# Sixteen matmuls of the last expert moved into the exponentials of the second attention, and the weighted values two steps behind in one bank

## The chip, the core and the metric

The kernel runs on one core of a Trainium2 chip. The metric is the time of one execution in microseconds (us). The engines are TensorE (PE; its weight loads are shown apart as PEld), VectorE (DVE), ScalarE (ACT), GpSimd (POOL) and SyncE (SP), which issues DMAs here.

## What is computed

Eight sequences of 512 tokens with 128 channels go through two layers of attention, each followed by a mixture of experts. Each of the four parts is put between two layer norms:

```python
x = x + _layernorm(_L0_attn_ref(_layernorm(x), Wq, Wk, Wv, Wo))     # 16 heads of 64, 4 key heads, rope, causal
x = x + _layernorm(_L0_ffn_ref(_layernorm(x), ...))                 # 8 routed experts (top 2) and a shared one
x = x + _layernorm(_L1_attn_ref(_layernorm(x), w_Q, w_K, w_V))      # 16 heads of 8, no mask
x = x + _layernorm(_L1_ffn_ref(_layernorm(x), ...))                 # 4 experts, top 2 of them

# the experts of the first layer, all of them for every token
acc = acc + we[:, None] * _ffn(xf, w1, b1, w2, b2)                  # _ffn: gelu(x @ w1.T + b1) @ w2.T + b2
# the second attention
scores = jnp.einsum('bhtd,bhsd->bhts', q, k) / jnp.sqrt(HD)
attn = jnp.einsum('bhts,bhsd->bhtd', jax.nn.softmax(scores, axis=-1), v)
```

Everything is float32.

## The kernel before

Each engine has its own program, written out by hand, and semaphores join them. The four parts of a sequence are called a (first attention), b (first experts), c (second attention) and d (second experts). They overlap across sequences: for i from 1 to 6 a round has `phase_b(i, i - 1)`, the experts b of sequence i together with attention c of sequence i-1; then `c_out(i - 1)`; then `phase_a(i + 1, "d", i - 1)`, the first attention of the next sequence beside the experts d; then a `bridge`. The same pairing stands once more behind the rounds (b of sequence 7 with c of sequence 6), and `phase_end` pairs d of sequence 6 with c of sequence 7. So there are eight second attentions, six of them in rounds.

Within `phase_b` the experts come as pieces: ("up", e, f) is one 128x512 matmul of expert e (L672) whose result ScalarE turns by gelu into `hid` (L904); ("down", e, t) is four 128x128 matmuls for one block of 128 tokens (L680), and after the fourth block VectorE adds the expert to `acc`, weighted by its gate (L1242). `interleave` sets their order between the sixteen steps of the maxima of attention c (matmuls L603, reduction L1136). Behind the last maxima stand, on TensorE: two down pieces of expert 7, a transposition of the maxima (L612, "turn"; ScalarE copies it to `mrow`, L966), the other two down pieces of expert 7, the four of expert 8, and then `c_main`, the attention itself.

`c_main` has 16 steps y. TensorE issues in step y the scores w = 2y and 2y+1, each as two matmuls L627 and two L631 (the second subtracts the maxima) into a pair of PSUM banks, 2(w mod 3) and the next one; so scores w wait until exponential w-3 has left its pair (semaphore `c_exp`). ScalarE takes the exponential of 128x1024 scores at once (L894) into `pt1`, a ring of 4 slots. Then TensorE issues the weighted values y-1 (four matmuls L643 with 9 columns each, which read exponentials 2y-2 and 2y-1). Four of these fill one bank, 6 and 7 by turns; VectorE copies it to `zt` (L1149, four copies, hg = 0 to 3). In step 16 the four transposes L445 of the next sequence's normalised input stand ahead of the last weighted values. `c_out` transposes `zt` (L662) after the fourth copy, and all that follows hangs on it.

VectorE does in `phase_b`: the accumulations of experts 7 and 8, `b_out` (statistics of `acc`, a root on GpSimd by `norm_scale("bo")`, scaling, residual), then the four copies, with the next sequence's statistics behind the second (L1022, L1026) and its scaling behind the third (L1043). Down pieces write bank 7, those of the last expert bank 6.

A float32 matmul stands twice in the trace (two passes), one of the type float32r (L627, L631, L603) once.

Of the kernel before, what the change touches and what calls it, by code (L numbers as in the profile page):

```python
# [7 lines left out]
ACT = mybir.ActivationFunctionType  # L8
F32 = mybir.dt.float32
F32R = mybir.dt.float32r  # L10
# [3 lines left out]
P = 128  # L14
NSEQ, T, C = 8, 512, 128
NB = T // P
# [3 lines left out]
H1, D1 = 16, 8  # L20
E0, E1 = 8, 4
# [10 lines left out]
SC1 = float(D1) ** -0.5  # L32
# [5 lines left out]
YBANK, YLAST = 7, 6  # L38
SBANK = 3
QKBANK, VBANK = 0, 2  # L40
GROUPS = 4
HQ = H1 // GROUPS
QUADS = NB * H1 // GROUPS
STACKS = (((0, 0), (1, 0), (2, 0)), ((3, 0), (0, 1), (1, 1)), ((2, 1), (3, 1)))
# [22 lines left out]
    return [p for p in pieces if p not in after], after  # L67


def interleave(n):  # L70


    pieces = expert_pieces(n)
    head, body, tail = pieces[:NF], pieces[NF:-2 * NB], pieces[-2 * NB:]
    order, used = list(head), 0
    for u, gap in enumerate((NF, NB - 1, 0)):
        order.append(("stack", u, 0))
        order += body[used:used + gap]
        used += gap
    while ("bias", 0, 0) not in body[:used]:  # L80
        order.append(body[used])
        used += 1
    rest, at = body[used:], 0
    for v in range(QUADS):
        order.append(("max", v, 0))
        while at < len(rest) * (v + 1) // QUADS:
            order.append(rest[at])
            at += 1
    return order + [("split", 0, 0)] + tail[:NB // 2] + [("turn", 0, 0)] + tail[NB // 2:]


def sandwich_kernel(nc, io):
    with ExitStack() as ctx:
# [28 lines left out]
        ps = ctx.enter_context(nc.psum_tensor("ps", [P, 8, 512], F32))  # L122
# [25 lines left out]

        r_q = region(32)
        qs = nc.alloc_sbuf_tensor_at("qs", [P, H0, T], F32R, offset=r_q[0])  # L150
        pt1 = sub(r_q, "pt1", [P, 4, 2, T])
        zt = sub(r_q, "zt", [P, 4, T])
        chi, clo = sub(r_q, "chi", [P, 2, T], F32R), sub(r_q, "clo", [P, 2, T], F32R)
        r_k = region(16)
        ks1 = nc.alloc_sbuf_tensor_at("ks1", [P, KV0, T], F32R, offset=r_k[0])
        ks2 = nc.alloc_sbuf_tensor_at("ks2", [P, KV0, T], F32R, offset=r_k[0] + 8192)
# [96 lines left out]
        def y_bank(k, b, e):  # L253

            n = FFN[k]["n"]
            parted = k == "d" and b < NSEQ - 2
            return YLAST if e == n - 1 or parted and e == n - 2 else YBANK


# [56 lines left out]
        def _(pool):  # L316
# [95 lines left out]
            bridge(1, None)  # L412
            for i in range(1, NSEQ - 1):
                c_residual(i - 1)
                norm_scale("bo", i)
                norm_scale("ai", i + 1)
                norm_scale("co", i - 1)
                phase_a(i + 1, "d", i - 1, i)
                bridge(i + 1, i - 1)
# [19 lines left out]
        def _(pe):  # L439
# [176 lines left out]
            def c_main(b, k, n, following):  # L616


                def scores(w):
                    hg, kb, gp = w // 8, (w // 2) % 4, w % 2  # L620
                    if w >= 3:
                        pe.wait_ge(c_exp, 32 * b + w - 2)
                    if w == 0:
                        pe.wait_ge(c_mrow, b + 1)
                    for g in range(2):
                        rows = slice(64 * gp + 32 * g, 64 * gp + 32 * g + 32)
                        pe.matmul(ps[:, 2 * (w % 3) + g, :], kst[rows, hg, kb * P:kb * P + P], qst[rows, hg, :],  # L627
                                  start=True, stop=False)
                    for g in range(2):
                        rows = slice(64 * gp + 32 * g, 64 * gp + 32 * g + 32)  # L630
                        last = pe.matmul(ps[:, 2 * (w % 3) + g, :], turn[rows, hg, :], mrow[rows, :],  # L631
                                         start=False, stop=True)
                    last.then_inc(c_s2, 1)

                def weighted_values(y):
                    hg, kb = y // 4, y % 4
                    pe.wait_ge(c_exp, 32 * b + 2 * y + 2)
                    if kb == 0 and hg == 0:
                        pe.wait_ge(f_acc[k], FFN[k]["n"] * n + FFN[k]["n"])
                    if kb == 0 and hg >= 2:  # L640
                        pe.wait_ge(c_z, 4 * b + hg - 1)
                    for g in range(4):
                        last = pe.matmul(ps[32 * g:32 * g + D1 + 1, 6 + hg % 2, :], vs[:, kb, 4 * hg + g, :],  # L643
                                         pt1[:, (2 * y + g // 2) % 4, g % 2, :],
                                         start=(kb == 0), stop=(kb == NB - 1), skip_group_check=True)
                    last.then_inc(c_pv, 1)

                for y in range(16 + 1):
                    if y < 16:
                        scores(2 * y)  # L650
                        scores(2 * y + 1)
                    if y == 16 and following is not None:
                        pe.wait_ge(c_exp, 32 * b + 30)
                        to_channels(*following)
                    if y >= 1:
                        weighted_values(y - 1)

            def c_out(b):
                pe.wait_ge(c_z, 4 * b + 4)
# [92 lines left out]

            def experts_and_attention(k, b, c, done, following):

                for what, e, m in interleave(FFN[k]["n"])[done:]:
                    if what == "stack":
                        c_stacks(c, e)
                    elif what == "max":
                        c_max_scores(k, b, c, e)
                    elif what == "turn":  # L760
                        c_turn(c)
                    elif what != "split":
                        piece(k, b, what, e, m)
                c_main(c, k, b, following)
# [67 lines left out]
        def _(act):  # L832
# [55 lines left out]
            def c_main(b):  # L888
                for w in range(32):
                    act.wait_ge(c_s2, 32 * b + w + 1)  # L890
                    if w >= 4:
                        act.wait_ge(c_pv, 16 * b + (w - 4) // 2 + 1)
                    bank = 2 * (w % 3)
                    act.activation(pt1[:, w % 4], ps[:, bank:bank + 2, :], ACT.Exp, scale=SC1).then_inc(c_exp, 1)  # L894

            def piece(k, b, what, e, m):
                g = FFN[k]
# [62 lines left out]

            def experts_and_attention(k, b, c):

                for what, e, m in interleave(FFN[k]["n"]):
                    if what == "turn":
                        act.wait_ge(c_mt_ps, c + 1)
                        act.activation(mrow[:], ps[:, SBANK, :], ACT.Copy).then_inc(c_mrow, 1)  # L966
                    elif what == "stack" and e < 2:
                        act.wait_ge(c_stack_ps, len(STACKS) * c + e + 1)
                        for bank, (hq, keys) in enumerate(STACKS[e]):
                            act.activation((kst if keys else qst)[:, hq, :], ps[:, bank, :],  # L970
                                           ACT.Copy).then_inc(c_kst if keys else c_qst, 1)
                    elif what in ("up", "weights"):
                        piece(k, b, what, e, m)
                c_main(c)
# [31 lines left out]
        def _(dve):  # L1006
            CH = {"a": 2 + 4, "b": 2 + 16 + 4, "c": 2 + 1, "z": 1 + 4, "d": 2 + 15 + 4}
            done = {}
# [133 lines left out]
                dve.tensor_tensor(nmw[:, :, :, 1:2 * HQ:2], nm1[:], nmw[:, :, :, 0:2 * HQ:2].bitcast(F32),  # L1142
                                  ALU.subtract).then_inc(c_nmp, 1)

            def c_main(b, k, n):

                for hg in range(4):
                    dve.wait_ge(c_pv, 16 * b + 4 * hg + 4)
                    dve.tensor_copy(zt[:, hg, :], ps[:, 6 + hg % 2, :]).then_inc(c_z, 1)  # L1149
                    if k is not None and hg == 1:  # L1150
                        norm_in_stats(k, n)
                    if k is not None and hg == 2:
                        norm_in_scale(k, n)

            def c_out(b):
                dve.wait_ge(c_zt, b + 1)
# [137 lines left out]

            def experts_and_attention(k, b, c):

                for what, e, m in interleave(FFN[k]["n"]):
                    if what == "stack" and e == 2:
                        c_stack(c, e)
                    elif what == "max":  # L1300
                        c_max(c, e)
                    elif what == "split":
                        c_max_split(c)
                    elif what in ("bias", "down"):
                        piece(k, b, what, e, m)
# [22 lines left out]
            def phase_b(b, c, k, n):  # L1328

                experts_and_attention("b", b, c)  # L1330
                b_out(b)
                c_main(c, k, n)

            dve.memset(rt["comb"][:, :, E0:E0 + 1], 1.0).then_inc(s_comb1, 1)
            dve.wait_ge(s_comb1, 1)
# [82 lines left out]
```

## Time and profile before

| | |
|---|---|
| median of 3 runs | 2127.8 us (2127.43 to 2131.44) |
| the profiled execution | 2131.31 us, its span 2129.3 us |
| mean granted clock of TensorE | 0.955 of 2.4 GHz |
| busy share | PE 91%, DVE 60%, ACT 53%, POOL 13% |
| exponentials of the second attention (L894) | 256, 239.7 us busy |

The span runs from the first instruction to the last. Busy shares are means over stages with different limits: in the stage that the change touches ScalarE is busy almost without a break, and in the stage ahead of it TensorE is.

### The profile page before, as it was taken

Reading aid. Unit: us, or ns where it says so; the run is one execution under the profiler, and the core shown is the slowest. Engines: PE = TensorE matmul, PEld = TensorE weight load, DVE = VectorE, ACT = ScalarE, POOL = GpSimd, SP = SyncE. Lnnn points to the kernel's source line nnn. Section 1 sums busy time; section 2 is a strip of 40 time slices with the busy share of each in tenths; the row PEclk is TensorE's granted clock in tenths of the full one; section 3 lists DMA queues with packets and bytes.
Section 4 is the critical chain, followed back from the end, with each engine's and each line's share of the span. In section 5 each row is a group of like instructions: output and inputs, shape, how many; then the busy total and the mean of one; then the engine's idle time right before and its main releaser. Section 6 shows DMA issues by size and latency. Waiting matters only on the chain.

```text
span 2129.3 us, 31893 instructions
## 1 busy us (share of the span) xinstructions
PE 1931.9 (91%) x12224; PEld 1213.5 (57%) x12224; DVE 1282.5 (60%) x3097; ACT 1129.3 (53%) x2126; POOL 268.8 (13%) x401
## 2 busy tenths in 40 slices
PE   3979999989998899989999899998999889998787
PEld 2656766456664666636665466645666456663334
DVE  4762666458573685646765576646857368563633
ACT  1734654637536574366645565363753657436162
POOL 4021010030101201021010301003010120101001
PEclk7999999999999999999999999999999999999698
DMA  5616000043000600007000250004300060000000
GB/s 163 232 39 185 1 6 1 1 125 93 11 1 1 198 21 11 1 22 196 1 11 1 80 139 6 6 1 129 90 11 1 1 198 21 6 1 1 1 6 6
DMA packets 44770, 107.68 MB, mean 51 GB/s; under 512 B 6078, under 2 KB 7115, under 8 KB 44107
## 3 DMA queue, kind: packets, MB, share of 16 engines
q1 hardware_dynamic: 43946, 103.55, 17.2%
q8 instruction: 97, 1.59, 0.3%
q0 software_dynamic: 672, 2.10, 0.3%
q14 instruction: 55, 0.44, 0.1%
HBM read 61.59 MB, written 44.04 MB: 50 GB/s over the span
## 4 chain that ended last, share of the span: by engine, by line
PE 61%; DVE 14%; ACT 6%; DMA 4%; issue 4%; POOL 2%; SPq 1%; DVEq 0%; POOLq 0%; ACTq 0%
PE ps L680 15%; PE ps L672 13%; PE ps L500 6%; PE ps L509 5%; DMA rotated<-lo 4%; ACT pt L894 4%; PE ps L643 3%; DVE nm L1136 3%; PE ps L485 3%; PE ps L603 3%; PE ps L519 2%; PE ps L486 2%; DVE pb L1092 2%; DVE nm L1083 1%; PE ps L627 1%
## 5 line engine op out<-in xcount | busy, mean ns | idle before, releaser
L904 ACT ACTIVATE hid<-ps,f0b 128x512 f32<-128x512 f32 x288 | 196.1, 688 | 321.1 <-PE ps L672 288.7
L1136 DVE TENSOR_REDUCE nm<-ps 128x4 f32<-128x2048 f32 x128 | 293.2, 2290 | 89.3 <-PE ps L603 89.3
L858 ACT ACTIVATE pb<-ps,nm 128x128 f32<-128x128 f32 (+3 forms) x512 | 268.5, 532 | 126.3 <-DVE nm L1083 125.7
L680 PEld LDWEIGHTS ps<-f0w,hid 128*128 128x128 f32 x2304 | 273.8, 193 | 42.6 <-issue 40.2
L680 PE MATMUL ps<-f0w,hid 128*128 128x128 f32 x2304 | 285.7, 279 | 0.0
L1083 DVE TENSOR_REDUCE nm<-ps 128x1 f32<-128x128 f32 (+3 forms) x512 | 233.9, 485 | 71.1 <-PE ps L486 64.0
L894 ACT ACTIVATE pt<-ps 128x1024 f32<-128x1024 f32 x256 | 239.7, 1023 | 33.0 <-PE ps L631 33.0
L672 PE MATMUL ps<-xta,f0w 128*128 128x512 f32 x504 | 247.0, 615 | 2.2 <-ACT xta L835 2.2
L346 POOL TENSOR_SCALAR rstd<-mv 128x2 f32<-128x2 f32 x128 | 27.9, 218 | 1660.3 <-DVE mv L1026 1658.7
L485 PE MATMUL ps<-ks,qs 128*128 128x128 f32 (+3 forms) x512 | 204.0, 400 | 0.0
L1242 DVE SCALAR_TENSOR_TENSOR acc<-ps,comb,acc 128x128 f32<-128x128 f32 x416 | 116.8, 343 | 136.0 <-PE ps L680 135.7
L500 PE MATMUL ps<-ident,pb 128*128 128x128 f32 x1280 | 171.7, 282 | 15.2 <-DVE acc L1242 8.3
L500 PEld LDWEIGHTS ps<-ident,pb 128*128 128x128 f32 x1280 | 142.2, 144 | 51.1 <-DVE pb L1092 31.6
L486 PE MATMUL ps<-ks,qs 128*128 128x128 f32 (+3 forms) x512 | 168.5, 329 | 0.0
L1092 DVE TENSOR_SCALAR pb<-pb,rsum 128x128 f32<-128x128 f32 (+3 forms) x512 | 163.2, 383 | 4.5
L509 PE MATMUL ps<-ptt,v 128*64 128x512 f32 (+3 forms) x1024 | 164.3, 444 | 0.0
L904 ACT ACTIVATE hid<-ps,f1b 128x512 f32<-128x512 f32 x128 | 87.2, 687 | 145.4 <-PE ps L672 123.8
L643 PE MATMUL ps<-pt,vs 128*9 128x512 f32 x1024 | 133.9, 595 | 20.4 <-ACT pt L894 14.0
L483 PE MATMUL ps<-maskb,identb 128*128 128x128 bf16 x512 | 118.3, 231 | 34.3 <-DMA qs<-rotated 28.6
L680 PEld LDWEIGHTS ps<-f1w,hid 128*128 128x128 f32 x1024 | 127.9, 203 | 22.0 <-issue 10.3
L672 PEld LDWEIGHTS ps<-xta,f0w 128*128 128x128 f32 x504 | 87.5, 192 | 86.6 <-issue 77.6
L680 PE MATMUL ps<-f1w,hid 128*128 128x128 f32 x1024 | 131.8, 289 | 4.7 <-ACT hid L904 4.7
(153 smaller groups left out, 2621.6 us busy)
## 6 DMA issues: line engine op xcount, KB each, us to landing
qs<-rotated SPq DMA_DIRECT2D x128, 256.0 KB, 4.9
rotated<-hi SPq DMA_DIRECT2D x40, 512.0 KB, 6.2
rotated<-lo SPq DMA_DIRECT2D x40, 512.0 KB, 7.0
ks<-rotated SPq DMA_DIRECT2D x64, 256.0 KB, 6.4
f0w<-f0w SPq DMA_DIRECT2D x2, 2304.0 KB
x<-x SPq DMA_DIRECT2D x8, 256.0 KB, 2.7
f1w<-f1w SPq DMA_DIRECT2D x2, 1024.0 KB
out<-x POOLq DMA_DIRECT2D x8, 256.0 KB, 2.4
```

The lines of the kernel that those rows point to most:

```text
L485: pe.matmul(s, q, ks1[:, h // 4, 0:n], start=False, stop=False, skip_group_check=True)
L486: pe.matmul(s, q, ks2[:, h // 4, 0:n], start=False, stop=True, skip_group_check=True).then_inc(a_s, 1)
L500: last = pe.transpose(ps[:, bank, col:col + P], pb[:, h % 2, SEG[i] + P * kb:SEG[i] + P * kb + P], ident[:])
L509: last = pe.matmul(ps[64 * s:64 * s + 64, 7, P * kb:T], v0[:, kb, D0 * kv:D0 * kv + D0], ptt[:, (2 * j + s) % 3, TSEG[kb]:TSEG[kb] + n], s ...
L672: pe.matmul(ps[:, 4 + u % RING, :], g["w1"][:, e, m * P:m * P + P], xt_tile(k, b)[:], start=True, stop=True).then_inc(f_h[k], 1)
L680: last = pe.matmul(ps[:, y_bank(k, b, e), m * P:m * P + P], hid[e % 2][:, f, m * P:m * P + P], g["w2"][:, e, f, :], start=(f == 0), stop=( ...
L858: act.activation(pb[:, h % 2, SEG[i]:SEG[i] + n], ps[:, u % 4, 0:n], ACT.Exp, bias=nm[:, u % 8:u % 8 + 1], accum_out=sums[:, h % 2, i:i + ...
L894: act.activation(pt1[:, w % 4], ps[:, bank:bank + 2, :], ACT.Exp, scale=SC1).then_inc(c_exp, 1)
L904: act.activation(hid[e % 2][:, m, :], ps[:, 4 + u % RING, :], ACT.Gelu_apprx_tanh if k == "b" else ACT.Gelu, bias=g["b1"][:, e, m:m + 1]). ...
L1083: dve.tensor_reduce(nm[:, u % 8:u % 8 + 1], ps[:, u % 4, 0:P * (u % NB + 1)], AX_X, ALU.max, negate=True).then_inc(a_nm, 1)
L1092: last = dve.tensor_scalar(seg, seg, rsum[:, h % 2, i:i + 1], None, ALU.mult)
L1136: dve.tensor_reduce(nm1[:, i, :, hq], ps[:, 0:GROUPS, :], AX_X, ALU.max, negate=True).then_inc(c_nm, 1)
```

## The change

In the rounds (sequences 1 to 6, `put_off`) the four down pieces of expert 8 leave the end of `interleave` and stand in `c_main`, one each behind the weighted values of the steps 2, 5, 8 and 11 (`LATE`). They write bank 7. The weighted values of all eight attentions run two steps behind the scores in place of one (`LAG`), all in bank 6; the first group of each later quad waits for the copy of the quad before. `pt1` has six slots. On VectorE the accumulation of expert 8 stands behind the second copy and the next sequence's statistics, and `b_out` behind the third copy and the scaling. On GpSimd the two `norm_scale` change places. `chi` and `clo` get another address to make room.

```diff
+SLOTS = 6
+PVBANK = 6
+LAG = 2
+LATE = (2, 5, 8, 11)
...
+def put_off(k, b):
+
+    return k == "b" and 1 <= b < NSEQ - 1
...
+    if put_off(k, b):
+        tail = tail[:NB]
     return order + [("split", 0, 0)] + tail[:NB // 2] + [("turn", 0, 0)] + tail[NB // 2:]
...
+            if put_off(k, b):
+                return YBANK
             return YLAST if e == n - 1 or parted and e == n - 2 else YBANK
...
                 c_residual(i - 1)
+                norm_scale("ai", i + 1)
                 norm_scale("bo", i)
-                norm_scale("ai", i + 1)
...
                     if kb == 0 and hg == 0:
-                        pe.wait_ge(f_acc[k], FFN[k]["n"] * n + FFN[k]["n"])
-                    if kb == 0 and hg >= 2:
-                        pe.wait_ge(c_z, 4 * b + hg - 1)
+                        pe.wait_ge(f_acc[k], FFN[k]["n"] * n + FFN[k]["n"] - put_off(k, n))
+                    if kb == 0 and hg >= 1:
+                        pe.wait_ge(c_z, 4 * b + hg)
...
-                for y in range(16 + 1):
+                for y in range(16 + LAG):
...
-                    if y >= 1:
-                        weighted_values(y - 1)
+                    if y >= LAG:
+                        weighted_values(y - LAG)
+                    if put_off(k, n) and y in LATE:
+                        piece(k, n, "down", FFN[k]["n"] - 1, LATE.index(y))
...
-                    if w >= 4:
-                        act.wait_ge(c_pv, 16 * b + (w - 4) // 2 + 1)
+                    if w >= SLOTS:
+                        act.wait_ge(c_pv, 16 * b + (w - SLOTS) // 2 + 1)
...
-            def c_main(b, k, n):
+            def c_main(b, k, n, late=None):
 
                 for hg in range(4):
                     dve.wait_ge(c_pv, 16 * b + 4 * hg + 4)
-                    dve.tensor_copy(zt[:, hg, :], ps[:, 6 + hg % 2, :]).then_inc(c_z, 1)
+                    dve.tensor_copy(zt[:, hg, :], ps[:, PVBANK, :]).then_inc(c_z, 1)
                     if k is not None and hg == 1:
                         norm_in_stats(k, n)
+                        if late is not None:
+                            piece("b", late, "down", E0, NB - 1)
                     if k is not None and hg == 2:
                         norm_in_scale(k, n)
+                        if late is not None:
+                            b_out(late)
```

The order on TensorE behind the transposition of the maxima in the first round, before (L612 is the transposition, L680 a down piece's matmul, `hid_105` belongs to expert 7 and `hid_101` to expert 8, L627 and L631 are scores, L643 weighted values):

```order
L612 MATMUL ps<-ident,nmw 128x128 x4
L680 MATMUL ps<-f0w_61,hid_105 128x128 x8
L680 MATMUL ps<-f0w_61,hid_101 128x128 x16
L627 MATMUL ps<-qst,kst 128x512 x2
L631 MATMUL ps<-mrow,turn 128x512 x2
```

and now, where the lines are L626, L696, L641, L645 and L657 in the same order:

```order
L626 MATMUL ps<-ident,nmw 128x128 x4
L696 MATMUL ps<-f0w_61,hid_105 128x128 x8
L641 MATMUL ps<-qst,kst 128x512 x2
L645 MATMUL ps<-mrow,turn 128x512 x2
L641 MATMUL ps<-qst,kst 128x512 x2
```

The sixteen matmuls of expert 8 are gone from here. In the attention that follows, the end of step 1 on TensorE was before:

```order
L627 MATMUL ps<-qst,kst 128x512 [waits c_exp]
L627 MATMUL ps<-qst,kst 128x512
L631 MATMUL ps<-mrow,turn 128x512 x2
L643 MATMUL ps<-pt_91,vs 9x512 [waits acc_b,c_exp]
L643 MATMUL ps<-pt_91,vs 9x512 x3
L627 MATMUL ps<-qst,kst 128x512 [waits c_exp]
```

and it has now, in step 2, with the first piece between the weighted values and the next scores:

```order
L641 MATMUL ps<-qst,kst 128x512 [waits c_exp]
L641 MATMUL ps<-qst,kst 128x512
L645 MATMUL ps<-mrow,turn 128x512 x2
L657 MATMUL ps<-pt_93,vs 9x512 [waits acc_b,c_exp]
L657 MATMUL ps<-pt_93,vs 9x512 x3
L696 MATMUL ps<-f0w_61,hid_101 128x128 [waits acc_b,g_b]
L696 MATMUL ps<-f0w_61,hid_101 128x128 x3
L641 MATMUL ps<-qst,kst 128x512 [waits c_exp]
```

The piece stands behind weighted values and ahead of scores that wait for an exponential. On VectorE the four copies were parted by the next sequence's statistics and its scaling (`x_79` is that sequence) and by nothing else:

```order
L1149 COPY zt<-ps 128x512 x2
L1022 BN_STATS st<-x_79 128x6 x2
L1026 BN_AGGR mv<-st 128x2 x2
L1022 BN_STATS st<-x_79 128x6 x2
L1026 BN_AGGR mv<-st 128x2 x2
L1149 COPY zt<-ps 128x512
L1043 TENSOR_SCALAR xn<-x_79,mv,rstd 128x128 x4
L1149 COPY zt<-ps 128x512
```

and now, from behind these statistics on, the accumulation of expert 8 (L1262) and `b_out` (L1038 on `acc` to the second L1076) stand between them too:

```order
L1262 SCALAR_TENSOR_TENSOR acc<-ps,comb,acc 128x128 x4
L1165 COPY zt<-ps 128x512
L1059 TENSOR_SCALAR xn<-x_79,mv,rstd 128x128 x4
L1038 BN_STATS st<-acc 128x6 x2
L1042 BN_AGGR mv<-st 128x2 x2
L1038 BN_STATS st<-acc 128x6 x2
L1042 BN_AGGR mv<-st 128x2 x2
L1073 TENSOR_SCALAR acc<-acc,mv,rstd 128x128 x2
L1076 TENSOR_TENSOR x_81<-x_80,acc 128x256
L1073 TENSOR_SCALAR acc<-acc,mv,rstd 128x128 x2
L1076 TENSOR_TENSOR x_81<-x_80,acc 128x256
L1165 COPY zt<-ps 128x512
```

The third copy moved behind the accumulation, the fourth behind the whole of `b_out`.

## Rows read from the trace of the kernel before

**Rows 1.** The page: busy time by engine, and the chain's largest lines.

```profile
PE 1931.9 (91%) x12224; PEld 1213.5 (57%) x12224; DVE 1282.5 (60%) x3097; ACT 1129.3 (53%) x2126; POOL 268.8 (13%) x401
PE ps L680 15%; PE ps L672 13%; PE ps L500 6%; PE ps L509 5%; DMA rotated<-lo 4%; ACT pt L894 4%; PE ps L643 3%; DVE nm L1136 3%; PE ps L485 3%; PE ps L603 3%; PE ps L519 2%; PE ps L486 2%; DVE pb L1092 2%; DVE nm L1083 1%; PE ps L627 1%
```

**Rows 2.** Timeline of PE: start us, duration us, engine, line, operation, records [idle before].

```profile
390.56 5.52 PE L680 MATMUL ps<-f0w,hid 128*128 128x128 f32 x48
396.01 0.51 PE L627 MATMUL ps<-qst,kst 32*128 32x512 f32 x4
396.34 0.41 PE L631 MATMUL ps<-mrow,turn 32*128 32x512 f32 x4
```

**Rows 3.** Timeline of ACT around the start of the exponentials.

```profile
390.75 0.60 ACT L966 ACTIVATE mrow<-ps 128x512 fp32r<-128x512 f32 x1 [1.53 <-PE ps L612]
391.37 1.28 ACT L894 ACT_TABLE_LOAD   x1
396.78 29.97 ACT L894 ACTIVATE pt<-ps 128x1024 f32<-128x1024 f32 x32 [4.12 <-PE ps L631]
```

**Rows 4.** Timeline of ACT, windows of one (x1) or two (x2) exponentials.

```profile
396.78 1.02 ACT L894 ACTIVATE pt<-ps 128x1024 f32<-128x1024 f32 x1 [4.12 <-PE ps L631]
...
403.27 2.01 ACT L894 ACTIVATE pt<-ps 128x1024 f32<-128x1024 f32 x2
404.26 1.94 ACT L894 ACTIVATE pt<-ps 128x1024 f32<-128x1024 f32 x2
...
407.01 2.01 ACT L894 ACTIVATE pt<-ps 128x1024 f32<-128x1024 f32 x2
```

**Rows 5.** Timeline of PE, one step among the exponentials, the second pass apart.

```profile
402.51 1.04 PE L643 MATMUL ps<-pt,vs 128*9 128x512 f32 x8 [0.18 <-ACT pt L894]
402.95 0.61 PE L643 MATMUL ps<-pt,vs 128*9 128x512 f32 x4
403.49 0.52 PE L627 MATMUL ps<-qst,kst 32*128 32x512 f32 x4
403.82 0.41 PE L631 MATMUL ps<-mrow,turn 32*128 32x512 f32 x4
404.34 1.05 PE L643 MATMUL ps<-pt,vs 128*9 128x512 f32 x8
```

**Rows 6.** Timeline of PE where one shape of matmul follows another.

```profile
374.56 0.50 PE L603 MATMUL ps<-kst,qst 32*128 32x512 f32 x4
375.00 0.49 PE L680 MATMUL ps<-f0w,hid 128*128 128x128 f32 x2
...
395.80 0.28 PE L680 MATMUL ps<-f0w,hid 128*128 128x128 f32 x1
...
396.57 0.39 PE L627 MATMUL ps<-qst,kst 32*128 32x512 f32 x2
```

**Rows 7.** Timeline of DVE: first and last of `b_out`, third copy, scaling, fourth copy.

```profile
397.28 0.49 DVE L1022 BATCH_NORM_STATS2 st<-acc 128x6 f32<-128x128 f32 x2
...
401.02 0.42 DVE L1060 TENSOR_TENSOR x<-x,acc 128x256 f32<-128x256 f32 x1
...
420.42 0.69 DVE L1149 COPY zt<-ps 128x512 f32<-128x512 f32 x1 [5.33 <-PE ps L643]
421.03 1.11 DVE L1043 TENSOR_SCALAR xn<-x,mv,rstd 128x128 f32<-128x128 f32 x4
427.91 0.69 DVE L1149 COPY zt<-ps 128x512 f32<-128x512 f32 x1 [5.77 <-PE ps L643]
```

**Rows 8.** Timeline of PE at the end of the exponentials.

```profile
425.94 0.66 PE L445 MATMUL ps<-ident,xn 128*128 128x128 f32 x4
426.80 1.05 PE L643 MATMUL ps<-pt,vs 128*9 128x512 f32 x8 [0.20 <-ACT pt L894]
428.75 1.94 PE L662 MATMUL ps<-ident,zt 128*128 128x128 f32 x16 [0.91 <-DVE zt L1149]
```

**Rows 9.** Windows: stretch, its length, busy us (records) of each engine, granted clock.

```profile
396.00:426.60 30.60, 27.67 (x253) 7.52 (x252) 8.80 (x33) 29.82 (x32) 3.73 (x8) 1.00 0.00 1
```

More of the change, by code:

```diff
@@ L67, in beside_attention, with interleave @@
     return [p for p in pieces if p not in after], after
-def interleave(n):
+def put_off(k, b):
+    return k == "b" and 1 <= b < NSEQ - 1
+def interleave(k, b, n):
     pieces = expert_pieces(n)
@@ L150, in sandwich_kernel @@
         qs = nc.alloc_sbuf_tensor_at("qs", [P, H0, T], F32R, offset=r_q[0])
-        pt1 = sub(r_q, "pt1", [P, 4, 2, T])
+        chi = nc.alloc_sbuf_tensor_at("chi", [P, 2, T], F32R, offset=r_q[0])
+        clo = nc.alloc_sbuf_tensor_at("clo", [P, 2, T], F32R, offset=r_q[0] + 4096)
+        pt1 = sub(r_q, "pt1", [P, SLOTS, 2, T])
         zt = sub(r_q, "zt", [P, 4, T])
-        chi, clo = sub(r_q, "chi", [P, 2, T], F32R), sub(r_q, "clo", [P, 2, T], F32R)
         r_k = region(16)
@@ L638, in weighted_values @@
                     if kb == 0 and hg == 0:
-                        pe.wait_ge(f_acc[k], FFN[k]["n"] * n + FFN[k]["n"])
-                    if kb == 0 and hg >= 2:
-                        pe.wait_ge(c_z, 4 * b + hg - 1)
+                        pe.wait_ge(f_acc[k], FFN[k]["n"] * n + FFN[k]["n"] - put_off(k, n))
+                    if kb == 0 and hg >= 1:
+                        pe.wait_ge(c_z, 4 * b + hg)
                     for g in range(4):
-                        last = pe.matmul(ps[32 * g:32 * g + D1 + 1, 6 + hg % 2, :], vs[:, kb, 4 * hg + g, :],
-                                         pt1[:, (2 * y + g // 2) % 4, g % 2, :],
+                        last = pe.matmul(ps[32 * g:32 * g + D1 + 1, PVBANK, :], vs[:, kb, 4 * hg + g, :],
+                                         pt1[:, (2 * y + g // 2) % SLOTS, g % 2, :],
                                          start=(kb == 0), stop=(kb == NB - 1), skip_group_check=True)
                     last.then_inc(c_pv, 1)
-                for y in range(16 + 1):
+                for y in range(16 + LAG):
                     if y < 16:
@@ L753, in experts_and_attention @@
             def experts_and_attention(k, b, c, done, following):
-                for what, e, m in interleave(FFN[k]["n"])[done:]:
+                for what, e, m in interleave(k, b, FFN[k]["n"])[done:]:
                     if what == "stack":
@@ L890, in c_main @@
                     act.wait_ge(c_s2, 32 * b + w + 1)
-                    if w >= 4:
-                        act.wait_ge(c_pv, 16 * b + (w - 4) // 2 + 1)
+                    if w >= SLOTS:
+                        act.wait_ge(c_pv, 16 * b + (w - SLOTS) // 2 + 1)
                     bank = 2 * (w % 3)
-                    act.activation(pt1[:, w % 4], ps[:, bank:bank + 2, :], ACT.Exp, scale=SC1).then_inc(c_exp, 1)
+                    act.activation(pt1[:, w % SLOTS], ps[:, bank:bank + 2, :], ACT.Exp, scale=SC1).then_inc(c_exp, 1)
             def piece(k, b, what, e, m):
@@ L961, in experts_and_attention @@
             def experts_and_attention(k, b, c):
-                for what, e, m in interleave(FFN[k]["n"]):
+                for what, e, m in interleave(k, b, FFN[k]["n"]):
                     if what == "turn":
@@ L1295, in experts_and_attention @@
             def experts_and_attention(k, b, c):
-                for what, e, m in interleave(FFN[k]["n"]):
+                for what, e, m in interleave(k, b, FFN[k]["n"]):
                     if what == "stack" and e == 2:
@@ L1330, in phase_b @@
                 experts_and_attention("b", b, c)
-                b_out(b)
-                c_main(c, k, n)
+                if put_off("b", b):
+                    c_main(c, k, n, b)
+                else:
+                    b_out(b)
+                    c_main(c, k, n)
             dve.memset(rt["comb"][:, :, E0:E0 + 1], 1.0).then_inc(s_comb1, 1)
```

## The prediction

> **What bounds the kernel now.** I read the page first: TensorE is busy for 91% of the span, and the chain that ended last spends its largest shares on L680 and L672, the experts' matmuls [rows 1]. So TensorE time that leaves the experts' stage is worth its full length, if it lands where TensorE has room. The timeline of one second attention says how much room there is. After the last maxima TensorE runs 48 records of L680 without a gap, and only then the first scores [rows 2]; ScalarE has had the turned maxima ready since 391.35 and its table since 392.65, and then sits idle until 396.78 [rows 3]. From there the 32 exponentials take 29.97 us [rows 3], and TensorE is busy for 27.67 of the 30.60 us around them, at a granted clock of 1.00, the 2.4 GHz level [rows 9]. The share says 2.9 us of room for 3.6 us of new work; but a share doesn't say when the room comes, so I follow the ring instead.
>
> Exponentials start 0.92 us apart where nothing holds them (three steps from 404.26 to 407.01 are 2.75 us), and 0.99 apart at every fourth one (403.27 to 404.26) [rows 4]. The reason for the 0.99 stands in rows 5: the weighted values at 402.51 waited for the exponential before them, the next scores follow 0.98 later at 403.49, and the exponential of 404.26 starts 0.77 after these. The bound of this stage is thus ScalarE with a short loop of waits through TensorE.
>
> **The change part by part.** (1) *Sixteen matmuls leave the path ahead of the exponentials.* The trace records an fp32 matmul as two, so 32 of the 48 records go. 48 records in 5.52 us, the last lasting 0.28, are 0.1115 us each [rows 2]; 32 of them are 3.57 us. The first scores then start at about 392.44 and the first exponential at 393.2, which is later than the end of the turned maxima (391.35) and of the table load (392.65) [rows 3], so no new wait takes the place. Gain 3.57 us in each of six sequences (1 to 6).
>
> (2) *Weighted values two steps behind.* They no longer wait for the exponential just done, so the 0.99 becomes 0.92: the 32 exponentials take 31 x 0.917 + 1.02 = 29.45 us in place of 29.97. Gain 0.52 us in each of the eight attentions. At the end it costs: behind the last scores TensorE now has the weighted values 13, the four transposes and the values 14 ahead of 15. From the end of exponential 28 that is 0.05 (release) + 0.66 (one pair of scores, both worked out in 3) + 0.98 (values 13) + 0.59 (the transposes' 0.66 less the 0.07 by which another shape starts before their shown end, as at 395.80 to 396.01) + 0.88 (values 14, two passes of 0.44, with no change of shape behind them) = 3.16 [rows 5, 6, 8]; until exponential 31 ends it is 3 x 0.917 = 2.75. The last group then starts about 0.4 us after the last exponential, where it now starts 0.05 after it (426.80 against 426.75) [rows 3, 8]: loss 0.34 us. The very last attention has no transposes there and loses nothing.
>
> (3) *A piece on the ring.* This decides the case. With two slots of lag, the order on TensorE is: second scores of a step, weighted values, piece, first scores of the next step. The second scores wait for exponential 2y-2 to free its bank, so everything behind them starts from there. From the end of that exponential: release 0.05 (403.27 + 1.02 = 404.29, weighted values at 404.34) [rows 4, 5]; a pair of scores 0.33 from L627 to L631 [rows 5] and 0.33 from L631 to the weighted values; those 0.98 (402.51 to 403.49) [rows 5]; the piece; scores to exponential 0.77 [rows 4, 5]. The 0.33 from L631 on isn't shown. Its ends are 0.23, the next matmul in the same shape (396.34 to 396.57), and 0.43, from L603 in strips of 32 rows to L680 across all 128 (374.56 to 375.00), which holds some 0.1 of weight load as well [rows 2, 6]; I take 0.33. The piece is eight records: 0.21 from its first to its second start (two in 0.49 at 375.00, the second lasting 0.28), six steps of 0.1115, and 0.21 from its last start to the scores (395.80 to 396.01): 1.09 us [rows 2, 6]; with no cost for the two changes of shape it would be 0.89. Without a piece the loop takes 0.05 + 0.66 + 0.98 + 0.77 = 2.46 us, and ScalarE gives it 4 x 0.917 - 1.02 = 2.65: it fits, with 0.19 to spare. With a piece it is 3.55, and ScalarE waits 0.90 us. Nothing later gives that back, since ScalarE already runs at its own pace and TensorE can't run further ahead than three pairs of banks. Four pieces: loss 3.6 us, against the 3.57 gained in (1).
>
> (4) *One bank for the weighted values.* The first group of a quad now waits for the copy of the quad before. The copy starts 1.11 after its weighted values start (426.80 to 427.91) and takes 0.69 [rows 7, 8], and TensorE goes on 0.15 after it (428.75) [rows 8]: 1.95 us after the last group's start, where the next comes after 1.83 anyway. The 0.12 fits into the 0.19, and a piece lies between at the first of the three places. No cost; queued behind this wait are the scores, which would pay from 0.19 on.
>
> (5) *The experts' output normalisation (b_out) moves behind the third copy on VectorE*, with the last expert's accumulation ahead of it, and on GpSimd its root goes behind the next sequence's. Beginning to end it takes 4.16 us (397.28 to 401.44) [rows 7]. Counted back from the last exponential's end: the weighted values 11 start 5.7 us before it, the third copy 4.6 before, the scaling (1.11 us, 0.61 after the copy's start [rows 7]) ends 2.9 before, and the normalisation 1.3 after. The fourth copy can start 0.4 + 1.11 = 1.5 after. So it is covered, by 0.2 us. GpSimd has nothing else there; the root's operands are ready when it comes. The six-slot ring, the tiles that share an address and the DMA queues add no instruction to this stage.
>
> Sum: for six sequences -3.57 - 0.52 + 0.34 + 3.6 = -0.15 each, about -0.9; for the two without pieces -0.18 and -0.52. Together -1.6 us: the profiled execution goes from 2131.3 to 2129.7, and the median, which lies 3.5 below it, from 2127.8 to 2126.2. With the bounds of (3), 24 waits of 0.60 us (0.23 for the 0.33, 0.89 for the 1.09) to 1.0 (0.43 for the 0.33) in place of 0.90, it is 2119 to 2129. A measurement of this kernel can tell about 0.2%, 4.3 us, from no change.
>
> **The rivals.** *TensorE takes the pieces into its gaps.* If the banks let it run ahead, only its sum counts: sixteen steps of 1.64 us and four pieces are 30.6 us, 1.2 over ScalarE's 29.4, so 1.2 in place of 3.6 per sequence: 2126.2 - 14.4 = 2112. For it speaks the 2.9 us of idle time [rows 9]; against it that three pairs of banks hold the scores back. Cheaper changes of shape lie on the way there.
>
> *The score pairs run in order.* Each step has L627, L631, L627, L631, and the second L627 would wait for the first L631. A pair of pairs would then take 0.33 + 0.33 + 0.33 = 1.0 us in place of 0.66, a step 1.98, above ScalarE's 1.83, so that TensorE bounds all eight attentions: 16 x 1.98 = 31.7 and 4 x 1.09 against 30.0, less 3.57, is +2.5 us six times and +1.7 twice: 2146, slower. It decides as soon as a step takes over 1.87. Against it: four L627 start together at 403.49 and the four L631 at 403.82 [rows 5], and the weighted values came 0.85 after these. The Trainium skill, "TensorE: Matmul & The Clock Gate", Step-by-step, says that the reordering is of weight loads alone and that the matmuls stay in program order; by that rule this rival would hold and the sum be 2146, and the trace's starts don't agree with it.
>
> *VectorE's tail outlasts the cover.* If the normalisation ends later than I count, the fourth copy, and with it the transposes of L662 that wait for that copy (0.91 us idle at 428.75 [rows 8]), come late in six sequences. The cover ends at 0.2 us; slower by 0.2% needs 1.2 us more than counted. A delay of 1 us in all gives 2131.
>
> That the pieces aren't moved is excluded by the order of the instructions.
>
> **How the numbers follow.** The forecast (waits of 0.6 to 1.0 us per piece) has 0.60, pieces in the gaps 0.19, pairs in order 0.08, VectorE's tail 0.10, others 0.03. Faster by over 0.2% is below 2123.5: the second case and a fifth of the first, 0.31. Slower is above 2132.1: the pairs, half of the tail, the rest, and 0.02 of the first, 0.18. The range reaches into both rivals: 2116 to 2134.
>
> **What would show it.** In the changed profile: scores straight after 16 records of L680 and the first exponential some 3.6 us sooner; exponentials 0.92 apart but for four gaps of about 1.8 us, behind the pieces at steps 2, 5, 8 and 11; 33 us from the first to the last; the fourth copy 1.1 us after the last weighted values start. Gaps much under 1.5 us make the forecast too slow; L627 starts in pairs 0.33 apart, or a fourth copy that waits for nothing of TensorE's, make it too fast.

## The result, and the profile after

| | before | after |
|---|---|---|
| median of 5 runs each | 2129.28 us (2127.43 to 2133.01) | 2145.26 us (2140.21 to 2151.25) |
| ratio | | 1.0063 (95%: 1.0049 to 1.0076) |
| span of the profiled execution | 2129.3 us | 2143.2 us |
| mean granted clock | 0.955 | 0.950 |

The kernel is slower by 0.6%, outside the predicted range. The page of the changed kernel, with the lines that answer to [rows 1] and, as the third, the exponentials (their idle time before was 33.0 us):

```profile
PE 1958.2 (91%) x12224; PEld 1234.1 (58%) x12224; DVE 1282.3 (60%) x3097; ACT 1128.3 (53%) x2126; POOL 269.0 (13%) x401
PE ps L696 15%; PE ps L688 13%; PE ps L657 6%; PE ps L514 6%; PE ps L523 5%; DMA rotated<-lo 4%; PE ps L641 3%; DVE nm L1152 3%; PE ps L499 3%; PE ps L617 3%; PE ps L533 2%; PE ps L500 2%; DVE pb L1108 2%; PE ps L645 1%; DVE nm L1099 1%
L910 ACT ACTIVATE pt<-ps 128x1024 f32<-128x1024 f32 x256 | 238.5, 1050 | 48.4 <-PE ps L645 48.3
```

TensorE does the same 12224 records but is busy 26 us longer: its work takes more time. In the chain the exponentials have gone from the largest lines (before L894, 4%) and the weighted values have doubled (L657, 6% after 3%), so TensorE, not ScalarE, ends last among the exponentials. The timeline of ScalarE in the first round, the answer to [rows 3], shows where:

```profile
389.31 0.60 ACT L982 ACTIVATE mrow<-ps 128x512 fp32r<-128x512 f32 x1 [1.53 <-PE ps L626]
389.92 1.28 ACT L910 ACT_TABLE_LOAD   x1
391.75 5.61 ACT L910 ACTIVATE pt<-ps 128x1024 f32<-128x1024 f32 x6 [0.55 <-PE ps L645]
399.73 5.61 ACT L910 ACTIVATE pt<-ps 128x1024 f32<-128x1024 f32 x6 [2.37 <-PE ps L645]
406.13 5.60 ACT L910 ACTIVATE pt<-ps 128x1024 f32<-128x1024 f32 x6 [0.80 <-PE ps L645]
412.54 5.60 ACT L910 ACTIVATE pt<-ps 128x1024 f32<-128x1024 f32 x6 [0.81 <-PE ps L645]
418.95 7.44 ACT L910 ACTIVATE pt<-ps 128x1024 f32<-128x1024 f32 x8 [0.80 <-PE ps L645]
```

The first exponential now starts 1.84 us after the turned maxima end (391.75 less 389.91); before it was 5.43. That is 3.6 us sooner, as forecast. Three of the four gaps are alike, 0.80 us idle. The first is 2.37. TensorE's timeline there (start, duration, records, idle before):

```profile
390.99 0.51 PE L641 MATMUL ps<-qst,kst 32*128 32x512 f32 x4
392.83 0.50 PE L641 MATMUL ps<-qst,kst 32*128 32x512 f32 x2 [0.66 <-ACT pt L910]
393.75 0.50 PE L641 MATMUL ps<-qst,kst 32*128 32x512 f32 x2 [0.18 <-ACT pt L910]
394.66 0.50 PE L641 MATMUL ps<-qst,kst 32*128 32x512 f32 x2 [0.18 <-ACT pt L910]
395.35 1.90 PE L657 MATMUL ps<-pt,vs 128*9 128x512 f32 x8
397.18 1.84 PE L696 MATMUL ps<-f0w,hid 128*128 128x128 f32 x8
398.95 0.52 PE L641 MATMUL ps<-qst,kst 32*128 32x512 f32 x4
...
409.70 1.04 PE L657 MATMUL ps<-pt,vs 128*9 128x512 f32 x8
410.68 1.16 PE L696 MATMUL ps<-f0w,hid 128*128 128x128 f32 x8
```

The first weighted values take 1.90 us and the first piece 1.84; later on such a group takes 1.04, and a piece (here the third) 1.16. No idle time stands before either: the same instructions ran at little more than half their pace. The windows say why. Columns: stretch, length, busy us of PE, PEld, DVE, ACT and POOL, then the granted clock. The first five rows are the first round, the last three the second.

```profile
386.50:390.90 4.40, 4.40 (x38) 4.12 (x36) 0.30 (x2) 2.68 (x4) 0.00 (x0) 1.00 0.01 4
390.90:395.20 4.30, 3.28 (x26) 1.57 (x24) 1.12 (x4) 3.75 (x5) 0.00 (x0) 1.00 0.00 0
395.20:398.90 3.70, 3.70 (x18) 1.78 (x16) 0.00 (x0) 2.16 (x3) 0.00 (x0) 0.54 0.00 0
398.90:402.00 3.10, 3.10 (x34) 1.04 (x32) 0.00 (x0) 2.27 (x3) 0.00 (x0) 1.00 0.00 0
402.00:426.00 24.00, 23.90 (x216) 9.38 (x212) 7.19 (x29) 21.59 (x24) 3.28 (x8) 1.00 0.01 1
644.20:647.80 3.60, 2.77 (x22) 1.29 (x20) 1.12 (x4) 3.04 (x5) 0.00 (x0) 1.00 0.00 0
647.80:651.50 3.70, 3.53 (x14) 1.18 (x15) 0.00 (x0) 2.87 (x4) 0.00 (x0) 0.50 0.00 0
651.50:654.60 3.10, 3.10 (x20) 1.87 (x22) 0.00 (x0) 0.38 (x1) 0.00 (x0) 0.50 0.00 0
```

TensorE ends its dense stage at about 390.9 and then has scores alone, broken by waits for exponentials; the granted clock is still 1.00 (2.4 GHz). Behind that stretch it is 0.54, that is almost all of it at the 1.2 GHz level, and then 1.00 again. In the second round the 0.50 lasts longer. Before it was 1.00 [rows 9]. From the first exponential to the last the mean granted clock is 0.89 to 0.95 in each of the eight attentions of the changed kernel, and 1.00 in each before.

What that adds up to (us, from the first exponential's start to its last one's end, and to the start of the fourth copy):

| attention | 0 | 1 | 2 | 3 | 4 | 5 | 6 (no pieces) | 7 (no pieces) | before, each |
|---|---|---|---|---|---|---|---|---|---|
| exponentials | 34.63 | 35.86 | 35.81 | 34.61 | 35.83 | 35.81 | 32.15 | 30.63 | 29.97 |
| fourth copy | 36.13 | 37.36 | 37.31 | 36.11 | 37.33 | 37.31 | 33.65 | 31.80 | 31.13 |

By the last row the six rounds lose 34.8 us and gain 6 x 3.57 = 21.4 at the start; the other two lose 2.5 and 0.7. That makes +16.6, where the span grew by 13.9: the whole loss lies in the attentions, and 2.7 were gained elsewhere.

At the other end of the attention, DVE's answer to [rows 7] and PE's to [rows 8]:

```profile
423.43 0.48 DVE L1038 BATCH_NORM_STATS2 st<-acc 128x6 f32<-128x128 f32 x2
...
427.15 0.43 DVE L1076 TENSOR_TENSOR x<-x,acc 128x256 f32<-128x256 f32 x1
427.88 0.69 DVE L1165 COPY zt<-ps 128x512 f32<-128x512 f32 x1 [0.30 <-PE ps L657]
```

```profile
425.91 1.90 PE L657 MATMUL ps<-pt,vs 128*9 128x512 f32 x16
428.72 1.94 PE L678 MATMUL ps<-ident,zt 128*128 128x128 f32 x16 [0.91 <-DVE zt L1165]
```

The moved normalisation ends at 427.58, 0.30 us before the fourth copy can start, and the copy still waits for TensorE.

### The profile page after: what moved, and what is told of

Same layout as the page of the kernel before. It is cut to its first block, busy times and chain, and to the rows that moved or that the text cites. A ratio compares the mean times of both kernels' runs of the same rounds, so it can differ in the third digit from the quotient of the medians.

```text
span 2143.2 us, 31891 instructions
## 1 busy us (share of the span) xinstructions
PE 1958.2 (91%) x12224; PEld 1234.1 (58%) x12224; DVE 1282.3 (60%) x3097; ACT 1128.3 (53%) x2126; POOL 269.0 (13%) x401
## 4 chain that ended last, share of the span: by engine, by line
PE 67%; DVE 14%; DMA 4%; ACT 3%; POOL 2%; issue 2%; SPq 1%; DVEq 0%; POOLq 0%; ACTq 0%
PE ps L696 15%; PE ps L688 13%; PE ps L657 6%; PE ps L514 6%; PE ps L523 5%; DMA rotated<-lo 4%; PE ps L641 3%; DVE nm L1152 3%; PE ps L499 3%; PE ps L617 3%; PE ps L533 2%; PE ps L500 2%; DVE pb L1108 2%; PE ps L645 1%; DVE nm L1099 1%
## 5 line engine op out<-in xcount | busy, mean ns | idle before, releaser
L696 PEld LDWEIGHTS ps<-f0w,hid 128*128 128x128 f32 x2304 | 280.7, 196 | 68.6 <-issue 66.2
L696 PE MATMUL ps<-f0w,hid 128*128 128x128 f32 x2304 | 297.7, 283 | 0.0
L1262 DVE SCALAR_TENSOR_TENSOR acc<-ps,comb,acc 128x128 f32<-128x128 f32 x416 | 116.8, 343 | 138.7 <-PE ps L696 138.4
L657 PE MATMUL ps<-pt,vs 128*9 128x512 f32 x1024 | 140.8, 629 | 1.1 <-ACT pt L910 0.2
L696 PEld LDWEIGHTS ps<-f1w,hid 128*128 128x128 f32 x1024 | 126.8, 202 | 21.9 <-issue 10.3
L1165 DVE COPY zt<-ps 128x512 f32<-128x512 f32 x32 | 22.1, 692 | 194.0 <-PE ps L657 194.0
```

The source lines that it names most:

```text
L657: last = pe.matmul(ps[32 * g:32 * g + D1 + 1, PVBANK, :], vs[:, kb, 4 * hg + g, :], pt1[:, (2 * y + g // 2) % SLOTS, g % 2, :], start=(kb ...
L696: last = pe.matmul(ps[:, y_bank(k, b, e), m * P:m * P + P], hid[e % 2][:, f, m * P:m * P + P], g["w2"][:, e, f, :], start=(f == 0), stop=( ...
```

## The experiments

My theory after the result: with the weighted values two steps behind, steps 0 and 1 of `c_main` hold scores alone, and this light stretch costs the clock just when the first weighted values, and in the rounds the first piece, are due. The rivals put the fall down to what only the rounds have: the sixteen matmuls missing from the dense stage ahead, or the pieces. Every diff is against the changed kernel. The kernel before ran beside them, with a median of 2131.4 us beside the first four, and of 2131.7 beside the other three.

### The lag alone, no piece moved

```diff
 def put_off(k, b):
-    return k == "b" and 1 <= b < NSEQ - 1
+    return False
```

The order of the two `norm_scale` goes back as well, as in all kernels without moved pieces.

> The changed kernel without the moved pieces: all down pieces of expert 8 stand ahead of the attention as in the kernel before, b_out too; the lag of two steps, the one bank and the six slots stay in all eight attentions. Theory 1 (clock): with two steps of lag TensorE has only scores in the first two steps of an attention, which load it so little that its clock falls to 1.2 GHz about when the first weighted values come. Then the granted clock falls to 0.5 early in all eight attentions, the 32 exponentials take 30.6 to 32.2 us as in the two attentions without pieces of the changed kernel, and the time is 2140 to 2147. Theory 2 (the dense matmuls taken away ahead of the scores let the clock fall): the clock stays at 1.00, the exponentials take 29.1 us, and the time is 2123 to 2127. Theory 3 (a piece and its bank cost more than forecast, the clock only follows): as theory 2, 2123 to 2127.

Measured: 2145.96 us, ratio 1.0068 (1.0053 to 1.0082). With no piece moved and the dense stage whole, the time is that of the changed kernel. ScalarE in the third attention:

```profile
903.54 5.61 ACT L910 ACTIVATE pt<-ps 128x1024 f32<-128x1024 f32 x6 [4.12 <-PE ps L645]
910.69 1.94 ACT L910 ACTIVATE pt<-ps 128x1024 f32<-128x1024 f32 x2 [1.54 <-PE ps L645]
913.47 22.11 ACT L910 ACTIVATE pt<-ps 128x1024 f32<-128x1024 f32 x24 [0.84 <-PE ps L645]
```

and the windows around its first weighted values:

```profile
902.50:906.20 3.70, 2.86 (x24) 1.44 (x22) 2.49 (x13) 2.66 (x3) 1.06 (x3) 1.00 0.00 0
906.20:913.00 6.80, 6.62 (x34) 1.78 (x36) 1.96 (x6) 4.89 (x6) 0.81 (x2) 0.50 0.01 2
```

The first row is the stretch of scores, the second comes after it at 0.50. Two gaps of 1.54 and 0.84 us stand where the forecast had none. The exponentials of the eight attentions take 30.67, 29.43, 32.03, 30.80, 32.10, 32.15, 31.90 and 30.62 us. The mean clock among them is 0.89 to 0.94 in seven; in the second it is 1.00, and that one has the 29.43. So the light stretch doesn't cost the clock every time, but where the clock holds, the time is what step (2) forecast. Both rivals fall: the dense stage is whole, no piece is there, and the clock falls all the same. Over 29.5 us each the exponentials lose 13.7 us here; in the changed kernel it is more, since in the rounds the first piece runs at the low clock too.

### The pieces with the weighted values one step behind

```diff
-LAG = 2
+LAG = 1
```

> The changed kernel with a lag of one step in place of two; the pieces stay at the steps 2, 5, 8 and 11. Theory 1: the weighted values come from step 1 on, the clock stays at 1.00 in all eight attentions. A piece now stands behind weighted values that wait for the exponential just done: 0.05 + 0.98 + 1.09 + 0.77 = 2.9 us from its end to the next exponential but three, where ScalarE gives 3 x 0.92 - 1.02 = 1.7, so four gaps of 0.92 + 1.2 = 2.1 us; the exponentials take about 34.8 us, and the time is -3.6 + 4.8 = +1.2 us six times over the kernel before, 2134 to 2139. Theory 2: the sixteen matmuls are away as in the changed kernel, so the clock falls at the same place, the first gap is 3.4 us, and the time is 2145 or more. Theory 3: all four gaps are alike and the time is 2145 or more.

Measured: 2132.23 us, ratio 1.0002 (0.9993 to 1.0010), below the 2134 to 2139 that I expected. ScalarE, and the window at the start of the exponentials:

```profile
397.66 5.68 ACT L910 ACTIVATE pt<-ps 128x1024 f32<-128x1024 f32 x6 [0.56 <-PE ps L645]
404.33 5.68 ACT L910 ACTIVATE pt<-ps 128x1024 f32<-128x1024 f32 x6 [0.98 <-PE ps L645]
```

```profile
396.00:400.00 4.00, 3.16 (x29) 1.86 (x31) 1.13 (x4) 3.44 (x4) 0.00 (x0) 1.00 0.00 0
```

The pieces are there and the clock is 1.00 in all attentions. Without a step of lead each piece leaves ScalarE idle for about 1 us, 0.98 here, and the exponentials take 34.28: 4.3 more than before in each round, against the 3.57 gained at its start. By the attentions alone that is 4.8 us over the kernel before; the profiled run, 2136.05 us, shows them, the median of 11 runs has 0.9.

### The first weighted values a step sooner

```diff
-                    if y >= LAG:
+                    if y == 1:
+                        weighted_values(0)
+                    if y > LAG:
```

So step 1 has weighted values 0, step 2 has none (only its piece), and from step 3 on all is as in the changed kernel.

> The changed kernel with one group moved: the weighted values 0 come at step 1, the next ones at step 3, and from there on two steps behind as before. At step 2 the first piece stands where weighted values would. Theory 1: the clock stays at 1.00 in all eight attentions, the first piece costs nothing, three gaps of 1.87 us are left, the exponentials take 32.0 us in six attentions and 29.1 in two, and the time is 2118 to 2124, faster than the kernel before. Theory 2: the clock falls as in the changed kernel; only the 0.97 us of one piece is saved in six sequences, 2137 to 2141. Theory 3: four gaps, or three that are longer than 1.87; 2135 or more.

Measured: 2119.81 us, ratio 0.9950 (0.9931 to 0.9968): one group of four matmuls, put one step sooner, is worth 1.1%, some 24 us. By the fourth copies 22.9 of these lie in the attentions: 5 are the first piece's wait, which goes too (32.23 for 33.07 in six rounds), and the other 18 go with the clock. ScalarE, and windows, of the first round:

```profile
393.19 11.18 ACT L912 ACTIVATE pt<-ps 128x1024 f32<-128x1024 f32 x12 [0.55 <-PE ps L645]
405.17 5.61 ACT L912 ACTIVATE pt<-ps 128x1024 f32<-128x1024 f32 x6 [0.80 <-PE ps L645]
...
417.98 7.44 ACT L912 ACTIVATE pt<-ps 128x1024 f32<-128x1024 f32 x8 [0.80 <-PE ps L645]
```

```profile
391.00:395.00 4.00, 3.34 (x30) 2.28 (x28) 1.13 (x4) 3.43 (x4) 0.00 (x0) 1.00 0.00 0
395.00:399.00 4.00, 3.82 (x37) 1.89 (x40) 0.00 (x0) 4.00 (x6) 0.00 (x0) 1.00 0.00 0
```

The clock is 1.00 in all eight attentions. Twelve exponentials run without a gap: the first piece takes the place of weighted values and costs nothing, so three waits are left. The exponentials take 32.23 us.

### A filler in step 1

```diff
                     if y >= LAG:
                         weighted_values(y - LAG)
+                    if put_off(k, n) and y == 1:
+                        piece(k, n, "down", FFN[k]["n"] - 1, 0)
```

> The changed kernel with the first piece issued twice, at step 1 as a filler and again at step 2 in its place; the work is done double and the result of the first is overwritten. Nothing else moves. Theory 1: the filler keeps TensorE busy in the gap ahead of the first weighted values; the clock stays at 1.00 in the six attentions with pieces, with four gaps of 1.87 us and exponentials of 33.0 us, and falls as before in the two without; the time is 2145 - 2 x 1.6 - 4 x 2.8 = 2131 (2128 to 2135) in spite of 192 more records of matmul. Theories 2 and 3: more work on the ring doesn't make it faster, 2145 to 2152.

Measured: 2135.11 us, ratio 1.0013 (1.0004 to 1.0023). In the six rounds, which have the filler, the clock stays at 1.00, there are four gaps of 0.80 to 0.81 us idle, and the exponentials take 33.07. The two attentions without it still lose it. Windows: the first round's start and all of its exponentials, then the seventh attention:

```profile
393.00:398.00 5.00, 4.34 (x39) 3.23 (x41) 1.13 (x4) 4.43 (x6) 0.00 (x0) 1.00 0.00 0
394.89:427.96 33.07, 32.32 (x284) 13.20 (x280) 8.02 (x32) 29.86 (x33) 3.66 (x8) 1.00 0.00 1
1914.00:1918.00 4.00, 3.16 (x25) 1.57 (x23) 2.66 (x13) 2.82 (x4) 1.15 (x3) 0.95 0.00 0
1918.00:1921.00 3.00, 2.97 (x14) 0.63 (x12) 1.79 (x6) 2.79 (x4) 0.73 (x1) 0.50 0.02 5
```

So it isn't the order of the weighted values as such: a repeated piece in step 1 keeps the clock as well. The exponentials of the seventh and eighth take 31.91 and 30.62 us, 3.5 more than twice 29.5. Without that, this kernel would be at 2131.6: four waits on the ring and a full clock come out at the time of before, 2 us from what the prediction had.

### The sooner group without moved pieces

The edits of the first and the third experiment together.

> The lag alone with the clock kept: no pieces moved (they and b_out stand where they stand in the kernel before), the weighted values 0 at step 1, the next at step 3 and then two steps behind, one bank, six slots. Theory 1 (the clock made the loss of the lag): the clock stays at 1.00 in all eight attentions, exponentials 29.5 us, the fourth copy 31.0 us after the first exponential in seven attentions (31.13 before) and 30.7 in the last: -0.1 x 7 - 0.5, that is 1 us under the kernel before, 2127 to 2133 where that has 2131. Against it, if the lag or the one bank costs something by itself: 2136 or more.

Measured: 2129.75 us, ratio 0.9989 (0.9978 to 0.9999). ScalarE in the third attention, and windows there:

```profile
905.03 29.52 ACT L912 ACTIVATE pt<-ps 128x1024 f32<-128x1024 f32 x32 [4.13 <-PE ps L645]
```

```profile
903.50:907.20 3.70, 2.85 (x28) 1.73 (x30) 2.48 (x12) 2.17 (x3) 0.59 (x2) 1.00 0.00 0
907.20:913.00 5.80, 5.43 (x48) 1.63 (x40) 1.97 (x6) 5.80 (x7) 1.29 (x3) 1.00 0.01 3
```

The pair to the first experiment, 16 us apart by one group's place. Its first window is a trap: PE is shown busy for 2.85 of 3.70 us, and where the clock fell it was 2.86 of 3.70. That window ends soon after the group of weighted values starts (907.03); the one as far from the first exponential as that of the first experiment, 903.99 to 907.69, holds 0.66 us of the group, and PE is busy for 2.85 us there too. The busy share doesn't tell the two apart; what differs is that this kernel has a group across all 128 rows there, where the first experiment has only scores behind its last dense matmuls. All eight attentions are at 1.00. Two steps behind at a full clock is worth 0.46 us of exponentials per attention, and next to nothing in time.

### One piece, and two, into the steps without weighted values

With the order of the third experiment, step 2 is free for a piece, and so is step 0. The other pieces stay at the end of `interleave`.

```diff
-PVBANK = 6
+PVBANK = 7
-LATE = (2, 5, 8, 11)
+LATE = (2,)
...
-        tail = tail[:NB]
+        tail = tail[:2 * NB - len(LATE)]
...
-            if put_off(k, b):
-                return YBANK
...
-                        piece(k, n, "down", FFN[k]["n"] - 1, LATE.index(y))
+                        piece(k, n, "down", FFN[k]["n"] - 1, NB - len(LATE) + LATE.index(y))
```

> The same with one piece of expert 8 moved, at step 2, where no weighted values stand; the other three stay ahead of the attention. The last expert writes bank 6 and the weighted values bank 7. By the price of a piece on the ring (0.97 us of ScalarE's time where it stands beside weighted values, none where it takes their place) the exponentials take 29.5 us and start 0.9 us sooner: -0.9 - 0.1 in six sequences, -0.1 and -0.5: 6.6 us under the kernel before, 2122 to 2128 where that has 2131. If a piece costs 0.97 us there as well, it gains nothing against the lag alone: 2129 to 2133.

Measured: 2119.42 us, ratio 0.9939 (0.9923 to 0.9955), below the expected 2122. The clock is 1.00 in all eight attentions, the exponentials take 29.51 us without a gap from a piece, and they start 0.89 us sooner. ScalarE in the first round:

```profile
395.70 29.51 ACT L910 ACTIVATE pt<-ps 128x1024 f32<-128x1024 f32 x32 [3.23 <-PE ps L643]
```

With `LATE = (0, 2)`:

> The same with two pieces, at steps 0 and 2; two stay ahead of the attention. At step 0 TensorE waits for the first exponential anyway: from the first scores' start 0.66 + 1.09 + 0.77 = 2.5 us to exponential 2, which ScalarE can start 0.77 + 1.82 = 2.6 us after it. So the second piece should cost nothing either: exponentials 29.5 us and a start 1.8 us sooner, -1.8 - 0.1 in six sequences, 12 us under the kernel before, 2116 to 2122 where that has 2131. If the piece at step 0 delays the exponentials by its own length, it is like the kernel with one piece, 2122 to 2128.

Measured: 2112.43 us, ratio 0.9901 (0.9885 to 0.9917), the fastest of all, 1% under the kernel before and below the expected 2116. ScalarE and TensorE in the first round:

```profile
392.28 0.60 ACT L982 ACTIVATE mrow<-ps 128x512 fp32r<-128x512 f32 x1 [1.53 <-PE ps L624]
...
396.52 29.52 ACT L910 ACTIVATE pt<-ps 128x1024 f32<-128x1024 f32 x32 [2.34 <-PE ps L643]
```

```profile
396.42 1.16 PE L696 MATMUL ps<-f0w,hid 128*128 128x128 f32 x8
...
398.51 1.05 PE L655 MATMUL ps<-pt,vs 128*9 128x512 f32 x8 [0.19 <-ACT pt L910]
...
400.16 1.16 PE L696 MATMUL ps<-f0w,hid 128*128 128x128 f32 x8
```

Both pieces run, all 32 exponentials follow without a gap from a piece, and the start is 1.79 us sooner (392.88 to 396.52 is 3.64, before 5.43).

**What stays open.** By the attentions alone the kernels of the third, sixth and seventh experiments should gain 6.4, 6.6 and about 12 us; they gained 11.6, 12.3 and 19.3. The 5 to 7 us lie outside the attentions, as do 4 in the second. The mean granted clock over the whole span is a little higher than before (0.956, 0.959 and 0.960 after 0.955), and inside the attentions it is 1.00 in all four kernels, so less was lost to half-clock stretches elsewhere; why these went isn't shown. Runs of one kernel differ in the same way: the second experiment's reach from 2129.28 us at a mean clock of 0.959 to 2135.79 at 0.951.

## Why the prediction was wrong, point by point

- **(1) Sixteen matmuls off the path: right.** 3.57 us sooner forecast, 3.59 read (5.43 less 1.84), and no new wait.
- **(2) Weighted values two steps behind: this step failed.** It was priced at -0.52 and +0.34 us per attention, with the 1.00 of [rows 9] kept for the changed kernel. The tail was right: the last weighted values start 0.4 us after the last exponential. At a full clock the other part comes out too (29.51 for 29.45), in part by luck: most exponentials start 0.90 us apart there and not 0.917, and small waits, at the swaps of (4) and one near the start, take the difference back. But the step emptied two steps of weighted values, and the clock fell behind them: the first gap grew, and the exponentials of the rounds take 34.6 to 35.9 us where the filler's full clock leaves 33.07. That is 14.1 us over six, and 3.8 over the other two against 29.5, together 17.9. The miss, +16.0 measured for -1.6, is this term.
- **(3) A piece on the ring: right.** A wait of 0.90 us was forecast. With all four pieces waiting at a full clock the exponentials take 33.07, which is 0.89 per piece over 29.51; with three, 32.23 is 0.91 per piece. The gaps are 0.80 idle and about 1.07 of exponential, 1.87 from start to start, for "about 1.8". Even the piece's length fits: 410.68 to 411.77, where the next scores start, is the 1.09 worked out.
- **(4) One bank: nothing beside the pieces, a little without them.** In the rounds of the changed kernel the exponentials at the three swaps start 0.90 us apart like the others. Where no piece holds the ring and the clock is full, as in the fifth and seventh experiments, they start 0.96 to 0.99 apart there, some 0.06 to 0.09 more each, so the slack that I counted wasn't all there. It is within the 29.51.
- **(5) VectorE's tail: right.** The cover was put at 0.2 us and is 0.30.
- **The rivals.** Pieces didn't slip into gaps: each cost its wait. Score pairs in order: 2146 was its time, and 2145 came, for another reason. In the changed kernel the two pairs of L641 start at 400.60 and 400.80, both ahead of the first L645 at 400.94, and a step without a piece repeats after 1.83 us (406.04 to 407.87), not 1.98. The Trainium skill, "TensorE: Matmul & The Clock Gate", Step-by-step, says that matmuls stay in program order; these starts don't agree. The right number from a refuted mechanism shows nothing.

**What I could have read.** The trace of before had a fall of the clock behind a stretch of light work outside the attentions, in windows that the prediction didn't draw on:

```profile
437.00:441.00 4.00, 1.44 (x6) 0.40 (x4) 3.01 (x12) 0.59 (x1) 1.85 (x4) 1.00 0.00 2
441.00:444.40 3.40, 3.25 (x4) 1.52 (x5) 3.40 (x4) 1.98 (x3) 2.18 (x2) 0.50 0.00 0
```

Light work at 1.00 and then dense work at 0.50. The stretch is much lighter than the new one (1.44 busy of 4.00 us, against 3.28 of 4.30), so it is a hint and no more; by the mean clock of 0.955 some 190 us of the span (twice 0.045 of it) stood at the lower level. It would have been a rival: the first weighted values and the first piece at 1.2 GHz, 0.98 and 1.09 us more by doubling them, eight and six times, some 14 us. The Trainium skill, "TensorE: Matmul & The Clock Gate", A second HAM failure mode: psum-queue depth-cycling, describes, of another kernel, short idles between matmul groups that make the clock swing between its levels. The trace of the changed kernel agrees, with idles of 0.66, 0.18 and 0.18 us between the score pairs and a granted clock of 0.54 behind them; the fifth experiment kept 1.00 with idles of 0.66 and 0.19.

## What to carry to other kernels

A change that delays or removes TensorE's work can change the clock of what follows, so read the granted clock of the stretch that is thinned out and of the one behind it, and look in the trace for a stretch like the new one. Where a pipeline is given more lag, fill the first steps: here one group moved a step sooner turned 2145 us into 2120, or 2146 into 2130 without pieces. And put moved work into steps that have lost something; a piece added to a full step cost 0.9 us, in an emptied one nothing.

## What the runs showed of the hardware

I had not expected a clock that falls behind scores in strips of 32 rows while TensorE was shown busy for three quarters of the stretch (3.28 of 4.30); nor that two stretches of the same busy share (2.85 and 2.86 of 3.70) would part. What exactly the chip counts, these runs don't settle: every attention that had matmuls across all rows in step 1 kept its clock, and of the 18 that had none there (eight, eight and two, in three kernels) 17 lost it. That is a finding on this step alone: in the lighter stretch of the kernel before (1.44 us of 4.00) all six records go across 128 rows, and the clock fell behind it. The changes of shape cost about what was worked out for them: a piece takes 1.09 us between its neighbours in place of the 0.89 of eight records in a row. The Trainium skill, "TensorEngine Tiling (Array Packing)", Key Properties, says that a change of tiling mode drains TensorE; the 0.20 us, a tenth each way, fit that, though the rows don't show a drain as such.
